# Router logits of a fused two-block network: which operand of the product is stationary

**Profile.** How to read it: one execution, slowest core, us unless ns; L and a number is a source line. 1 busy time by engine, 2 the same in 40 slices (tenths; PEclk the granted TensorE clock), 3 DMA queues, 4 the chain that set the end, 5 groups by cost and what they waited for, 6 DMA issues and landing times.

```text
span 1898.0 us, 25836 instructions
## 1 busy us (share of the span) xinstructions
PE 1648.8 (87%) x9178; PEld 1582.1 (83%) x9178; DVE 1327.3 (70%) x1792; ACT 455.6 (24%) x710; POOL 438.9 (23%) x290
## 2 busy tenths in 40 slices
PE   3837566789999999677869989999999999999995
PEld 3635445689999999677768989999999999999995
DVE  6999999777777776799986776664544545454453
ACT  2223121223333332243332322321111111101110
POOL 3444444222222221454462322200000000000000
PEclk9857575899999999788878888899999999999998
DMA  7332230000000000100000000012010002110699
GB/s 176 86 86 89 53 109 13 27 1 1 0 0 0 0 0 1 56 17 18 0 1 15 20 18 17 34 40 73 22 44 22 25 20 95 39 35 32 56 111 60
DMA packets 110793, 71.63 MB, mean 38 GB/s; under 512 B 74212, under 2 KB 102806, under 8 KB 110486
## 3 DMA queue, kind: packets, MB, share of 16 engines
q1 hardware_dynamic: 105943, 70.87, 17.7%
q10 hardware_dynamic: 4800, 0.09, 0.2%
HBM read 56.70 MB, written 16.19 MB: 38 GB/s over the span
## 4 chain that ended last, share of the span: by engine, by line
PE 64%; DVE 24%; issue 8%; ACT 1%; POOL 1%; DVEq 0%; ACTq 0%; POOLq 0%
PE bank L1440 32%; PE bank L1112 9%; PE bank L1102 9%; PE bank L1528 4%; PE bank L1265 3%; DVE S L1351 2%; PE bank L1481 2%; DVE curh L341 2%; DVE pool L993 2%; DVE gate L967 1%; DVE D L274 1%; PE bank L731 1%; DVE hh L1629 1%; DVE SQ L330 1%; DVE codes L578 1%
## 5 line engine op out<-in xcount | busy, mean ns | idle before, releaser
L1440 PE MATMUL bank<-xhi,kwl 128*128 (+1 forms) x1024 | 349.5, 341 | 0.0
L1440 PE MATMUL bank<-xlo,kwh 128*128 (+1 forms) x1024 | 348.6, 340 | 0.0
L1440 PE MATMUL bank<-xhi,kwh 128*128 (+1 forms) x1024 | 348.3, 340 | 0.2 <-DVEq L1882 0.2
L1823 DVE TENSOR_TENSOR prod<-sgk,bank 128x392 f32<-128x392 f32 x128 | 72.0, 562 | 267.5 <-ACT sgk L1808 267.5
L1440 PEld LDWEIGHTS bank<-xhi,kwh 128*128 128x128 f32 x1024 | 192.7, 188 | 0.5 <-issue 0.5
L1440 PEld LDWEIGHTS bank<-xlo,kwh 128*128 128x128 f32 x1024 | 192.5, 188 | 0.0
L1440 PEld LDWEIGHTS bank<-xhi,kwl 128*128 128x128 f32 x1024 | 192.2, 188 | 0.0
L1808 ACT ACTIVATE sgk<-bank 128x392 f32<-128x392 f32 x128 | 63.8, 498 | 531.6 <-PE bank L1782 288.9
L1112 PE MATMUL bank<-HH,wq 128*128 128x392 f32 x512 | 184.7, 361 | 7.4 <-DVE HL L1177 7.4
L1102 PE MATMUL bank<-XH,wq 128*128 128x392 f32 x512 | 172.2, 344 | 3.1 <-DVE XH L978 3.1
L1112 PE MATMUL bank<-HL,wq 128*128 128x392 f32 x512 | 174.4, 341 | 0.0
(11 more groups left out here) (206 smaller groups left out, 3564.8 us busy)
## 6 DMA issues: line engine op xcount, KB each, us to landing
cwraw<-in_L_conv_conv_w SPq DMA_DIRECT2D x16, 576.0 KB, 3.9
kraw<-in_L_ffn_w_gate SPq DMA_DIRECT2D x16, 512.0 KB, 3.6
kraw<-in_L_ffn_w_up SPq DMA_DIRECT2D x16, 512.0 KB, 4.6
y_d<-XC SPq DMA_DIRECT2D x8, 784.0 KB, 3.9
fin<-y_d SPq DMA_DIRECT2D x8, 784.0 KB, 8.3
out<-fin SPq DMA_DIRECT2D x32, 196.0 KB, 12.3
X<-in_x SPq DMA_DIRECT2D x12, 392.0 KB, 6.4
raw<-in_L_ffn_up_kernel SPq DMA_DIRECT2D x8, 512.0 KB, 5.5
```

The costliest lines, as they stand in the source:

```text
L1440: mm = nc.tensor.matmul(dst, w(t), v(t), start=t == 0 and k == 0, stop=t == n - 1 and k == 2)
L1823: nc.vector.tensor_tensor(prod[:, f, :], sgk[:, f, :], banks[2 + f][:, 0:TC], ALU.mult).then_inc(k_prod, 1)
```

**Timings so far.**

| what | value |
|---|---|
| median of 3 runs | 1902.45 us (1899.97 to 1902.67) |
| profiled execution: its span | 1898.0 us |
| TensorE matmul busy | 1648.8 us (87%) |
| VectorE busy | 1327.3 us (70%) |
| chain that ended last: TensorE / VectorE | 64% / 24% |
| logits matmuls (L1481), stage from 975 to 1250 us | 256 records, 41.6 us busy |
| TensorE busy, 1078 to 1116 us (about one chunk) | 35.52 us, mean granted clock 0.87 |
| VectorE busy, same stretch | 26.36 us |
| TensorE's mean granted clock, 1228 to 1262 us | 1.00 |

**Computes.**

```python
xt = x.reshape(T, H)                                   # after the layer norm, H = 512
probs = jax.nn.softmax(xt @ w_router, axis=-1)         # logits: T x 32
topk_p, topk_idx = jax.lax.top_k(probs, TOPK)          # 4 of 32
topk_w = topk_p / (jnp.sum(topk_p, axis=-1, keepdims=True) + EPS)
...
shared = jax.nn.silu(xt @ shared_w_gate) * (xt @ shared_w_up) @ shared_w_down
out = out + shared
```

**Change tried.** The logits are computed with the router's weights stationary (128 x 32) and all 392 tokens moving, in 4 products into 32 partitions of bank 1, in place of 16 products of 98 tokens each. ScalarE copies the 32 x 392 result from the bank to a free row of `SQ`. Four transposes on TensorE turn it into the form that `route` reads, in bank 0. They stand in the second group of the down product (the last of the four tiles), after the second of its four outputs; `logits_ready` is now signalled by them.

```diff
-        def logits(c, b=0):
+        def logits(c, b=1):
             pe.wait_ge(normed, normed_by(ND0 + c))
+            wait_unless_first(pe, cst_ready, c)
+            for ct in range(CT):
+                mm = nc.tensor.matmul(banks[b][0:E, 0:TC], wr[:, ct, :], D[:, ct, :], start=ct == 0, stop=ct == CT - 1)
+            mm.then_inc(logits_raw, 1)
+
+        def turn_logits(b=0):
             for i in range(NT):
-                for ct in range(CT):
-                    mm = nc.tensor.matmul(banks[b][0:TT, i * E:(i + 1) * E], D[:, ct, i * TT:(i + 1) * TT], wr[:, ct, :],
-                                          start=ct == 0, stop=ct == CT - 1)
+                mm = nc.tensor.transpose(banks[b][0:TT, i * E:(i + 1) * E], SQ[0:E, 3, i * TT:(i + 1) * TT], ident[0:E, 0:E])
             mm.then_inc(logits_ready, 1)
...
                 for co in range(CT):
                     cs = slice(co * P, (co + 1) * P)
+                    if ahead and tiles[0] == ST - 1 and co == 1:
+                        pe.wait_ge(logits_kept, c + 2)
                     for t in tiles:
...
+                    if ahead and tiles[0] == ST - 1 and co == 1:
+                        turn_logits()
             mm.then_inc(s_down_done, 1)
...
-        logits(0, DBANK)
+        logits(0, DBANK - 1)
+        pe.wait_ge(logits_kept, 1)
+        turn_logits(DBANK)
...
+        def keep_logits(c, b=1):
+            act.wait_ge(logits_raw, c + 1)
+            nc.scalar.activation(SQ[0:E, 3, :], banks[b][0:E, 0:TC], ACT.Copy).then_inc(logits_kept, 1)
...
             if ahead:
+                keep_logits(c + 1)
                 softmax(c + 1)
 
+        keep_logits(0, DBANK - 1)
         residual(0, 0, 16)
```

More of the change, by code:

```diff
@@ L1424, in metaformer_kernel @@
     logits_ready = sem("logits_ready")
+    logits_raw, logits_kept = sem("logits_raw"), sem("logits_kept")
     shifted, exped, selected, sel_turned, cst_ready = (
```

**Effect.** The kernel now needs 0.76% more time.

The changed kernel takes 1916.18 us (median of 4 runs, 1914.41 to 1916.39), the kernel before 1901.76 us in the 4 runs beside it (1899.97 to 1902.67). The ratio is 1.0076 with a 95% interval of 1.0062 to 1.009: slower by 14.4 us. The forecast was 1929 us, between 1917 and 1939.

What follows compares the result with a forecast made beforehand. The prediction took the shared stage's loop to be closed through TensorE and VectorE by turns, with the late routing on the path. Delays of 21 + 4 + 2 = 27 us gave 1929 us, between 1917 and 1939.

Steps and rivals of the forecast that it cites:

- The routing leaves the shade of the down product and holds the additions back by 4 us a pass: Shared stage, VectorE: routing, before hidden under the down product, ends some 4.0 us after it, so additions and centring start 4 us later.
- The stall of step 1: TensorE, next pass: step 1 waits for the late additions and stalls for over 1 us.
- Logits at half pace take 5.3 us against 5.54, the transposes add 0.4 us, and TensorE ends the down product at about the same time as before: TensorE, shared stage: little work is removed, logits 5.3 us against 5.54, transposes add some 0.4, so the down product's end stays.
- Five passes at 4.2 us: Shared-stage loop: late routing adds 4.2 us to each of five passes, 21 us of the forecast 27.
- Some 4 us for the pass that TensorE sets, and 2 for the last chunk: Loop's end: about 4 us for the sixth pass, run on TensorE alone, about 2 where step 1 waits in the last chunk.
- The first logits, ahead of the loop, change nothing: Before the shared-stage loop: computing the first chunk's logits the new way was put at no change in time.
- The rival, that a steadier stream brings full pace back earlier and VectorE's later pauses absorb the delay, near 1895 us: Shared-stage passes: each gains about a microsecond, near 1895 us; chance of faster 0.05.

**Why the prediction was right in direction and wrong in size.**

The measured outcome, 14.4 us slower, has one main cause: the routing on VectorE now starts only when the down product is almost done, and the additions that release the next pass stand behind it. Moving only the routing's signal in the kernel before, with the old products kept, took 1926.1 us against 1903.79 for the kernel before beside it: 22.3 us. Moving the transposes early in the changed kernel, with the first residual's copy put back too, took 1888.1 us against 1913.64 with that copy put back alone: 25.5 us. The new products are a gain of 12.5 us where the routing is late (1913.64 against 1926.1) and of 15.7 us where it is early (1888.1 against 1903.79), which hides more than half of that cost. A second, smaller cause lies ahead of the loop: the copy of the first logits on ScalarE held VectorE up, and that stretch is 4.2 us longer in the trace.

- *The routing leaves the shade of the down product and holds the additions back by 4 us a pass.* Right, in place and size: in the changed kernel they began at 1123.67 us where TensorE had left the down product at 1119.78, 3.9 us later; before it was 0.2. The stall of step 1 behind them, forecast at over 1 us, was 0.79 to 0.88 us in the six passes. VectorE's instructions ran in the order of its program throughout: the additions had their data and did not pass the routing. The Trainium skill has the same in "TensorE: Matmul & The Clock Gate", section "Architectural detail": the queues of ScalarE and VectorE are strictly first in, first out. The trace agrees, with these 3.9 us.
- *Logits at half pace take 5.3 us against 5.54, the transposes add 0.4 us, and TensorE ends the down product at about the same time as before.* Here the prediction failed. The logits took 5.43 us where they ran at half pace all through, and the transposes put 0.58 us between two starts of the down product in place of 0.18, so 0.4: both as said. But the half pace was taken to reach into the down product as it did before, when it lasted for some 9.9 us from the logits' start (in the pass that was read in windows). With the new products it ended with the logits or sooner, which took 2.82 to 5.44 us, and the down product ran at 2.4 GHz from its first matmuls on. So the failed step is that TensorE would end the down product at about the same time: it left it 13.6 us after the logits' start, in place of 16.1 (means of six passes), 2.5 us sooner. The term was 4.2 us a pass; it measured 1.15 (232.72 us less 225.80, over six passes). In the kernel before with its routing's signal moved late and nothing else, which lacks the new products, TensorE stayed at 1.2 GHz for 9.4 us in the same pass and left the down product at 15.8 us on the average, and the six passes took 247.59 us, 3.6 each more than before. Which property of the new products does it (fewer weights to load, more columns moving at a time) was not tried.
- *Five passes at 4.2 us.* There are six before the one that TensorE alone sets. Here luck helped: had the count been right, the forecast would have been further off, by another 4.2 us.
- *Some 4 us for the pass that TensorE sets, and 2 for the last chunk.* The first came to 3.4 (centring to additions, 31.64 us against 28.29). In the last chunk step 1 did wait, 1.46 us, but from these additions to the last ones it is 24.20 us against 26.20, so 2.0 came back: TensorE had run ahead into that chunk while VectorE was still routing. Together 1.4 in place of 6.
- *The first logits, ahead of the loop, change nothing.* Wrong, by 4.2 us in the trace (19.49 us from the apply of the first chunk to the first centring of the loop, against 15.26). The wait that was put at nothing is on ScalarE: the new copy waits for TensorE's logits, and the copy of the first residual, which VectorE's split waits for, stands behind it. With the residual's copy put first again, the stretch fell from 19.49 to 14.66 us.
- *The rival, that a steadier stream brings full pace back earlier and VectorE's later pauses absorb the delay, near 1895 us.* Its first half came true and its second did not: the way from the additions to the next apply on VectorE stayed at 19.5 us, so the 3.9 us of the routing stayed on the path.

For TensorE's clock, the Trainium skill ("TensorE: Matmul & The Clock Gate", section "What's actually happening") says that "the default state is throttled, and activity releases the throttle", and names two states, 1.2 and 2.4 GHz. The granted clock agrees: 0.50 and 1.00, with values between only in windows that hold the change. That TensorE, busy without a break from the logits' start in either kernel, leaves the lower level after 9.9 us with one stream and after 5.6 us with the other, in the same pass, is what the two traces show.

**What to carry to other kernels.**

Before moving a product of TensorE, ask who reads its result, and what stands behind that reader in its own engine's order: here 5 us of small VectorE operations were free while TensorE had 10.7 us of other work ahead, and cost 4 us a pass once they began 1 us before its end. A new copy put at the head of an engine's program delays everything behind it, also what has nothing to do with the change. And do not carry a stretch at TensorE's lower level over from the old kernel as if it were a fixed time: here it lasted some 9.9 us with the old products and at most 5.6 with the new ones in a pass of the loop. At an equal clock the new products were worth almost nothing within themselves (2.75 us against 2.77), and through the clock 12 to 16 us in the kernel's time.

**What the runs showed of the hardware that was not expected.**

- In the kernel before, all six logits that waited for the apply ran at 1.2 GHz, 5.52 to 5.54 us, after pauses of 2.48 to 3.57 us. In the changed kernel pauses of 3.41 to 3.57 us were followed by logits of 2.82 to 5.44 us, so by none to all of them at the lower level; with the transposes early, pauses of 2.48 to 3.57 us by 2.82 to 4.51 us. A longer pause did not mean a longer stretch at 1.2 GHz. In one pass of the changed kernel the granted clock stayed at 1.00 all through a pause of 3.54 us, where in the kernel before it had fallen to 0.50 by the end of a pause of 2.48 us; what decides it is not shown.
- The passes of the changed kernel therefore differ among themselves: from the logits' start to the additions' start 15.83 to 18.54 us, where the kernel before has 16.24 to 16.45.
- VectorE, delayed by 7.58 us ahead of the loop, kept only 4.2 us of it, since its next operations no longer ran beside GpSimd's and were shorter: 0.98 us in place of 2.01 and 1.79 in place of 3.31 for the same split. With the residual's copy put first again they ran beside GpSimd's once more and took 1.39 and 3.31. That GpSimd's work is the reason was not tried by itself.
